# GNN edge convolution in float32: the first edge layer in four row tiles, the self-connection in the loop's flushes

## What was changed

The first edge layer of four quads is issued as four matmuls of 32 rows of weights and inputs each, on four row groups of the array, into four PSUM banks, once per half turn; before, one matmul of 128 rows served each quad, two quads ahead. The input rows are padded to 32, so the edge lengths take twice the bytes. SiLU, second layer and products use the four banks in turn. The self-connection products leave the prologue; each flush stages the chunk's columns of `h`, runs one matmul more and one VectorE pass more. In the prologue the early rows' centring, transposes and ReLU are pipelined, VectorE scales the early rows in place of ScalarE, and short matmuls on ones are put between the steps of TensorE. In the last quad of a turn VectorE builds parts of the next selection matrix between the tiles. The cut diff:

```diff
@@ -62,13 +63,15 @@
 HOTS = len(HOT_CUTS) - 1
+SEL_PARTS = (range(0, 2), range(2, 3), range(3, TQ))
 LAST_ORDER = (TQ - 1,) + tuple(range(TQ - 1))
...
 WARM_END = 1
+FILL = 4
 ROUND_UP = 0.51
-assert BODY * BASIS_ROWS == P
+assert GROUP * BASIS_ROWS == P and BODY == 2 * GROUP and BASIS <= BASIS_ROWS
 assert QUADS % BODY == 0 and SLOTS == BODY and EARLY < AHEAD < SLOTS
@@ -146,14 +149,17 @@
         xn = sb("xn", [P, CHUNKS, FEAT])
-        h_t = sb("h_t", [P, CHUNKS, P])
+        h_all = sb("h_all", [P, SLOTS_C, P])
+        h_t = h_all[:, LEAD:, :]
+        self_scale = sb("self_scale", [P, SLOTS_C])
+        h_stage = sb("h_stage", [P, 2, P])
         y_sb = xn
-        fc1_sb = sb("fc1_sb", [P, BODY, P])
-        len_sb = sb("len_sb", [P, (TURNS + 1) * QE])
+        fc1_sb = sb("fc1_sb", [P, P])
+        len_sb = sb("len_sb", [P, 2, QE])
         idx_sb = sb("idx_sb", [P, TILES + AHEAD * TQ], i32)
@@ -180,16 +186,14 @@
-        fc1_ps = [pb(f"fc1_ps{i}") for i in range(2)]
-        w_ps = [pb(f"w_ps{i}") for i in range(2)]
+        edge_ps = [pb(f"edge_ps{i}") for i in range(GROUP)]
         agg_ps = [pb(f"agg_ps{i}") for i in range(2)]
...
         flush_ps = pb("flush_ps")
-        last_ps = [flush_ps, w_ps[0]]
+        last_ps = [flush_ps, edge_ps[2]]
         rows_ps = win_ps[:, 0:FEAT]
         iota_ps = [a[:, NK * WIN:(NK + 1) * WIN] for a in agg_ps]
-        y_ps = w_ps + agg_ps
-        self_ps = [flush_ps, win_ps, agg_ps[1]]
+        xt_ps, y_ps = edge_ps[0:2], edge_ps[2:4] + agg_ps
@@ -297,12 +299,11 @@
-            def load_lengths(turn, done):
-                cols = bass.ds(turn * QE, QE)
-                sp.dma_start(len_sb[:, cols], lengths[:, cols]).then_inc(done, 16)
+            def load_lengths(half, turn):
+                cols = bass.ds((turn * 2 + half) * QE, QE)
+                sp.dma_start(len_sb[:, half, :], lengths[:, cols]).then_inc(s_len[half], 16)
             sp.sem_inc(s_out, 16)
-            sp.sem_inc(s_len, 16)
             sp.dma_start(idx_sb[:, :], src_idx).then_inc(s_idx, 16)
@@ -311,10 +312,11 @@
             sp.dma_start(dst_sb[:, :], dst_tiles).then_inc(s_dst, 16)
-            sp.dma_start(fc1_sb[:, :, :], fc1_w).then_inc(s_fc, 16)
-            load_lengths(0, s_len_first)
+            sp.dma_start(src_sb[:, :], src_rows[:, 0:P]).then_inc(s_src, 16)
+            sp.dma_start(fc1_sb[:, :], fc1_w).then_inc(s_fc, 16)
+            for half in range(2):
+                load_lengths(half, 0)
             sp.dma_start(ea_sb[:, TILES:, :], edge_at[:, TILES:, :]).then_inc(s_ea_first, 16)
-            sp.dma_start(src_sb[:, :], src_rows[:, 0:P]).then_inc(s_src, 16)
@@ -328,8 +330,9 @@
                     turn = r * TURNS + b
-                    sp.wait_ge(s_len, turn * 16 + 16)
-                    load_lengths(b + 1, s_len)
+                    for half in range(2):
+                        sp.wait_ge(fc1_done, turn * BODY + GROUP * (half + 1))
+                        load_lengths(half, b + 1)
                     sp.wait_ge(hot_apart, turn * HOTS + HOTS)
@@ -441,36 +444,25 @@
             relu(len(GROUPS) - 1)
-            for g in range(len(GROUPS), len(COL_GROUPS)):
-                if g == len(COL_GROUPS) - 1:
-                    act.wait_ge(s_src, 16)
-                    one_hot(0, 0)
+            ng = len(GROUPS)
+            centre(ng)
+            act.wait_ge(s_src, 16)
+            one_hot(0, 0)
+            for g in range(ng + 1, len(COL_GROUPS)):
                 centre(g)
...
                     deviations(CHUNKS, EARLY * TQ, 2)
-                relu(g)
...
-            def early_rows(q):
...
-                c, n = COL_GROUPS[len(GROUPS) + q]
-                act.wait_ge(s_y, len(GROUPS) + q + 1)
-                for k in range(n):
-                    last = nc.scalar.activation(y_early[:, c + k - CHUNKS, 0:FEAT],
-                                                y_ps[(len(GROUPS) + q) % 4][:, k * P:(k + 1) * P],
-                                                ACT.Copy, scale=y_scale[:, c + k:c + k + 1])
-                last.then_inc(s_early, 1)
...
-            def silu(i):
-                nc.scalar.activation(h_sb[:, i, :], fc1_ps[i][:, :], ACT.Silu,
+                relu(g - 1)
+            nc.scalar.preload_act_table(ACT.Silu)
+            relu(len(COL_GROUPS) - 1)
...
+            def silu(j):
+                nc.scalar.activation(h_sb[:, j % 2, :], edge_ps[j % GROUP][:, :], ACT.Silu,
                                      scale=C_FC1).then_inc(silu_done, 1)
-            act.wait_ge(s_scaled, 1)
-            for q in range(EARLY):
-                early_rows(q)
-                if q == 1:
-                    nc.scalar.preload_act_table(ACT.Silu)
-                    act.wait_ge(fc1_done, 1)
-                    silu(0)
+            act.wait_ge(fc1_done, GROUP)
+            silu(0)
+            silu(1)
@@ -484,11 +476,12 @@
-                        act.wait_ge(fc1_done, step + 2)
-                        silu((j + 1) % 2)
...
                         act.wait_ge(y_free, step + BODY + AHEAD + 1 - EARLY)
                         stage(bass.ds((b * BODY + j + AHEAD) * TQ, TQ), (j + AHEAD) % SLOTS)
...
+                        if j % GROUP < GROUP - 2:
+                            act.wait_ge(fc2_done, step + 2)
+                            silu(j + 2)
@@ -499,6 +492,12 @@
                             one_hot(0, turn * HOTS + HOTS)
...
+                        if j % GROUP == GROUP - 1:
+                            act.wait_ge(fc1_done, step + 1 + GROUP)
+                            act.wait_ge(fc2_done, step + 2)
+                            silu(j + 1)
+                            silu(j + 2)
@@ -634,40 +635,36 @@
                         ALU.is_equal, ALU.mult)
-                last.then_inc(sel_done, 1)
...
-            scales(CHUNKS, EARLY * TQ, y_early[:, :, FEAT], 2)
-            dve.sem_inc(s_scaled, 1)
+                if part[-1] == TQ - 1:
+                    last.then_inc(sel_done, 1)
...
             build_sel(TILES, 0, iota)
+            nc.vector.tensor_copy(self_scale[:, LEAD:], y_scale[:, 0:CHUNKS]).then_inc(s_blank, 1)
+            scales(CHUNKS, EARLY * TQ, y_early[:, :, FEAT], 2)
...
-            for g, (c, n) in enumerate(GROUPS):
-                dve.wait_ge(s_self, g + 1)
-                ps = self_ps[g % 3]
-                for k in range(n):
-                    last = nc.vector.scalar_tensor_tensor(
-                        x_sb[:, c + k, :], ps[:, k * P:(k + 1) * P], y_scale[:, c + k:c + k + 1],
-                        x_sb[:, c + k, :], ALU.mult, ALU.add)
-                last.then_inc(s_skip, 1)
-                if g == len(GROUPS) - 2:
...
-                    dve.wait_ge(s_skip, g + 1)
-                    nc.vector.memset(agg_ps[1][:, 0:NK * WIN], 0.0).then_inc(agg_done, 1)
...
-            dve.wait_ge(s_zero, 6)
-            dve.wait_ge(s_ea, 16)
+            def early_rows(g):
...
+                c, n = COL_GROUPS[g]
+                dve.wait_ge(s_y, g + 1)
+                nc.vector.tensor_tensor(
+                    columns(y_sb, c, n), y_ps[g % 4][:, 0:n * P].rearrange("p (c f) -> p c f", f=FEAT),
+                    y_scale[:, c:c + n].unsqueeze(2).to_broadcast([P, n, FEAT]), ALU.mult).then_inc(s_early, 1)
...
+            for g in range(ng, len(COL_GROUPS)):
+                early_rows(g)
             dve.wait_ge(s_early, EARLY)
-            dve.wait_ge(s_skip, len(GROUPS))
+            nc.vector.memset(agg_ps[1][:, 0:NK * WIN], 0.0).then_inc(agg_done, 1)
             for places in iota_ps:
...
             last.then_inc(s_iota, 1)
+            dve.wait_ge(s_zero, 6)
+            dve.wait_ge(s_ea, 16)
             dve.wait_ge(s_iota, 1)
@@ -687,6 +684,7 @@
                 dve.sem_inc(waits_met, 1)
+                nc.vector.tensor_copy(h_stage[:, half, :], h_all[:, bass.ds(c, 1), :].rearrange("p o f -> p (o f)"))
                 nc.vector.tensor_copy(stage_sb[:, :, half, :],
@@ -704,12 +702,16 @@
                 nc.vector.scalar_tensor_tensor(
+                    rows, ps[:, P:2 * P], self_scale[:, bass.ds(c, 1)], rows,
+                    ALU.mult, ALU.add).then_inc(skipped, 1)
+                dve.wait_ge(skipped, n)
+                nc.vector.scalar_tensor_tensor(
                     rows, ps[:, 0:P], attr_all[:, bass.ds(c, 1)], rows,
...
             dve.sem_inc(flushed, 2)
-            dve.wait_ge(s_blank, 2)
+            dve.wait_ge(s_blank, 5)
             with nc.vector.Fori(0, rounds) as r:
@@ -735,15 +737,15 @@
                                                              min_val=0, max_val=SLOTS_C * P - WIN)
-                        if j == 0:
...
+                        if j == 2:
                             last_base = nc.vector.value_load(base_row[0:1, QUADS:QUADS + 1],
                                                              min_val=0, max_val=SLOTS_C * P - WIN)
+                        if j == 3:
```

(143 more changed lines are left out.)

## What the kernel has to compute

```python
h = relu(layernorm(x))
s = attr * (h @ W_sc) / sqrt(32)          # self-connection, per irrep
y = attr * (h @ W_l1) / sqrt(32)          # table of rows that edges gather
w = silu(edge_length_embedded @ W_fc1 / sqrt(10)) @ W_fc2 / sqrt(100)   # 10 -> 100 -> 128
feat = products(w, y[edge_src], edge_attr)                # 256 numbers per edge
agg = segment_sum(feat, edge_dst) / sqrt(16)
z = attr * (agg @ W_l2) / sqrt(64)
out = x + sin(pi/8) * s + cos(pi/8) * z
```

## The kernel as it stood

| | before |
|---|---|
| device time, median of 3 runs (range) | 529.84 us (529.2 to 529.99) |
| profiled execution: its own time, its span | 530.34 us, 528.2 us |
| PE busy | 509.2 us, 96% |
| PE weight loads busy | 451.0 us, 85% |
| POOL busy | 384.7 us, 73% |
| DVE busy | 373.0 us, 71% |
| ACT busy | 261.0 us, 49% |
| chain that ended last | PE 68%, POOL 14%, issue 6%, DVE 5%, DMA 3% |
| mean granted TensorE clock | 0.984 of full speed |

### Profiler output for the unedited kernel

The page is one execution under the profiler, slowest core; times in us unless marked ns, Lnnn a source line. Parts: engine busy times, 40 slices in busy tenths (PEclk is TensorE's granted clock), DMA queues, the critical chain, the costliest instruction groups (busy, mean ns, idle before and its releaser), DMA issues.

```text
span 528.2 us, 13114 instructions
## 1 busy us (share of the span) xinstructions
PE 509.2 (96%) x3791; PEld 451.0 (85%) x3791; DVE 373.0 (71%) x1165; ACT 261.0 (49%) x708; POOL 384.7 (73%) x409
## 2 busy tenths in 40 slices
PE   7798999999999999999999999999999999999997
PEld 6777888888888988889898898888888878888885
DVE  8956876777668677676686777767767577567666
ACT  8675526436355265364453652644635535436422
POOL 7674777777777777777777777777777777777771
PEclk8878999999999999999999999999999999999999
DMA  9841223231232232322312322223223123223221
GB/s 245 239 131 31 52 62 79 60 83 51 59 80 55 55 84 57 82 54 55 84 50 60 79 55 68 72 57 82 54 55 84 50 60 80 54 56 83 52 57 35
DMA packets 28447, 38.82 MB, mean 73 GB/s; under 512 B 7550, under 2 KB 19710, under 8 KB 28438
## 3 DMA queue, kind: packets, MB, share of 16 engines
q0 software_dynamic: 12896, 26.44, 19.6%
q1 hardware_dynamic: 15541, 12.27, 8.0%
HBM read 35.21 MB, written 3.47 MB: 73 GB/s over the span
## 4 chain that ended last, share of the span: by engine, by line
PE 68%; POOL 14%; issue 6%; DVE 5%; DMA 3%; DVEq 1%; POOLq 0%; ACT 0%; SPq 0%; ACTq 0%
POOL y_src L373 14%; PE w_ps L881 13%; PE fc_ps L876 13%; PE agg_ps L951 12%; PE agg_ps L947 11%; PE win_ps L925 10%; PE flush_ps L915 3%; PE agg_ps L964 2%; DMA out_sb<-x_dram 2%; DMA y_src<-y_table,idx_now 1%; PE agg_ps L962 1%; PE flush_ps L910 1%; DVE xn L549 1%; DVE prod L752 1%; PE w_ps L835 1%
## 5 line engine op out<-in xcount | busy, mean ns | idle before, releaser
L373 POOL DMA_INDIRECT y_src<-y_table,idx_now x387 | 366.3, 946 | 127.2 <-issue 110.6
L464 ACT ACTIVATE h_sb<-fc_ps 128x512 f32<-128x512 f32 x105 | 62.7, 597 | 210.4 <-PE fc_ps L876 210.4
L630 DVE SCALAR_TENSOR_TENSOR sel<-agg_ps,dst_rel,ea_sb 128x168 f32<-128x168 f32 x416 | 134.4, 386 | 7.4 <-DVE prod L776 3.9
L925 PEld LDWEIGHTS win_ps<-xn,hot 128*128 128x128 f32 x650 | 85.9, 194 | 37.7 <-issue 37.7
L881 PE MATMUL w_ps<-c_sb,h_sb 128*128 128x128 f32 x840 | 112.6, 277 | 2.0 <-DVE out_sb L655 2.0
L876 PE MATMUL fc_ps<-len_sb,fc_sb 128*128 (+1 forms) x212 | 109.2, 597 | 0.6 <-issue 0.6
L428 ACT ACTIVATE hot<-src_sb,c_sb 128x128 f32<-128x128 int32 x330 | 105.0, 390 | 9.0 <-PE win_ps L925 8.9
L881 PEld LDWEIGHTS w_ps<-c_sb,h_sb 128*128 128x128 f32 x840 | 102.3, 192 | 2.6 <-issue 2.6
L749 DVE TENSOR_TENSOR prod<-w_ps,y_src 128x256 f32<-128x256 f32 x91 | 38.6, 425 | 91.7 <-DMA y_src<-y_table,idx_now 46.3
L951 PE MATMUL agg_ps<-sel,prod 128*128 128x126 f32 x728 | 103.4, 285 | 0.0
L947 PEld LDWEIGHTS agg_ps<-sel,prod 128*128 128x128 f32 x728 | 89.5, 192 | 15.3 <-issue 13.1
(11 more groups left out here) (104 smaller groups left out, 328.5 us busy)
## 6 DMA issues: line engine op xcount, KB each, us to landing
y_src<-y_table,idx_now POOLq DMA_INDIRECT x387
len_sb<-lengths_dram SPq DMA_DIRECT2D x14, 256.0 KB
out_dram<-out_sb SPq DMA_DIRECT2D x13, 128.0 KB, 1.9
y_table<-xn SPq DMA_DIRECT2D x6, 256.0 KB, 3.7
src_sb<-src_rows_dram SPq DMA_DIRECT2D x14, 64.0 KB
out_sb<-x_dram SPq DMA_DIRECT2D x1, 832.0 KB, 8.2
ea_sb<-edge_at_dram SPq DMA_DIRECT2D x1, 832.0 KB, 4.8
out_sb<-x_dram SPq DMA_DIRECT2D x1, 512.0 KB, 5.3
```

What stands on the lines that cost most here:

```text
L373: pool.indirect_dma_start(y_src[:, slot, t, 0:FEAT], None, y_table[:, :], bass.IndirectOffsetOnAxis(idx_now[:, slot, t:t + 1], 0),).then_i ...
L464: nc.scalar.activation(h_sb[:, i, :], fc1_ps[i][:, :], ACT.Silu, scale=C_FC1).then_inc(silu_done, 1)
L630: last = nc.vector.scalar_tensor_tensor(sel[:, i, t, :, :], places.unsqueeze(1).to_broadcast([P, NK, WIN]), dst_rel[:, bass.ds(col + t, 1) ...
L925: last = nc.tensor.matmul(rows_ps, hot[:, g % 2, (c - lo) * P:(c - lo + 1) * P], y_sb[:, c, :], start=(c == 0), stop=(c == CHUNKS - 1))
```

## Expected

The prediction took GpSimd's gathers, 1.25 us apart, to set the end. From 529.8 us it took 6.2 for pauses and 2.0 for TensorE's backlog and added 1.0 for the final flush: 522.6 us, range 520.3 to 528.5.

## Measured

New time over old: 1.110, so slower.

The change makes the kernel slower: 590.71 us median of five (585.82 to 597.93) against 529.2 us (527.98 to 529.99), a ratio of 1.110 with a 95% interval of 1.107 to 1.114. The profile is that of the 597.93 us, with a span of 596.1 us, so it is read by the turn and not by the total.

The account below looks back on a forecast made before the run.

Parts of the forecast that it names:

- GpSimd's fixed spacing of 1.25 us: Loop: GpSimd's 387 gathers cannot be issued faster than 1.25 us apart, so taking work off TensorE there wins nothing by itself.
- First products at about 40 us: Start of the loop: first products move from 49.55 to about 40 us, before GpSimd wants the slot at about 46.
- both pauses gone: Before the loop is full: GpSimd's idle 1.69 and 5.08 us, where 0.30 is usual, vanish; 1.39 + 4.78 = 6.2 us won.
- Four row tiles side by side: First edge layer: six of eight matmuls a turn, 0.86 us each, vanish from TensorE if the four tiles run in parallel.
- 2.0 us won from TensorE's backlog: Kernel's end: last matmul ends at 521.95 us, though last rows land near 518.9 and need about 1 us; 2.0 us won.
- 1.0 us lost in the last flush: Final flush: a second copy, a fifth matmul and a second pass per chunk add about 1.0 us.
- the prediction's 2.6 us from a gather to its rows: Kernel's end: a gather takes 2.60 us to land, so the last rows are there near 518.9 us.
- A turn of 36 to 37 us by estimate: Loop: a turn estimated at 36 to 37 us.
- thirteen turns of 36.5 us: Loop: thirteen turns from 40 us to 514 leave 36.5 us for each.
- The strongest way to the other side: Loop: VectorE drains four banks twice a turn, engines wait; at 38 us a turn, near 537 us; slower overall: chance 0.10.

## Afterwards

### Why the prediction was wrong

The prediction said 522.6 us in a range of 520.3 to 528.5, and faster with a chance of 0.86. The kernel took 590.7 us, median of five; without the two executions above 597 us it is 586.2 us, and that is compared below.

**The main cause.** Four row tiles fill four PSUM banks, and the next four may start only when VectorE's products have emptied all of them. This ties TensorE and VectorE into one chain twice a turn. The rest of the change lengthens VectorE's part of that chain: two register loads in quads 2 and 3, parts of the next selection matrix ahead of the last product of quad 7, and one copy and one pass more for each flush. TensorE idles longer, and its granted clock is halved in the stretch that follows, where it works alone. A turn grows from 35.67 to 42.43 us, read from an execution of 597.9 us. Neither half does this by itself: with the row tiles alone a turn took 36.40 us and the kernel 530.0; with all of the change but the row tiles it took 36.50 us and the kernel 527.8.

The clock is the larger part. When TensorE's idle time was filled with matmuls whose result is not used, the clock rose from 0.90 to 1.00, the turn fell to 38.72 us and the kernel from 586.2 to 548.3 us. The rest is waiting at full clock. Row tiles alone took 35.5 us in the turns in which their clock stayed at 1.00, no more than the kernel before. Of the 3.2 us between that and 38.72, 0.8 came back when the two register loads went back to quad 0 (539.2 us). About 0.8 are the heavier flushes, by two kernels that differ in the loop only by them and took 37.8 and 36.9 us a turn at one clock, 0.95. About 1.6 are left for the order of quad 7, in which the products alone take 1.2 us longer. Putting only VectorE's order back, the loads and quad 7, gave 540.5 us. With row tiles issued in pairs, so that two banks always stay ahead, a turn took 35.38 us at full clock and the kernel 528.3 us, with all of the additions in it.

**GpSimd's fixed spacing of 1.25 us, so TensorE's work in the loop is worth nothing.** The spacing held: no kernel gathered faster, and in the changed kernel GpSimd still moves at 1.25 us wherever its ring has room. But it no longer set the end there: the last gather started at 551.55 us, 44.6 us before the end, where it had been 11.9.

**First products at about 40 us, and both pauses gone: 6.2 us.** It held: 38.81 us, no pause up to 48 us. In the kernel without row tiles the last gather started 4.45 us earlier; the table had landed 1.2 us later there (first gather at 28.34 us against 27.15 before), and that took most of the rest.

**Four row tiles side by side, 0.86 us saved for each of six matmuls.** It held: four tiles took 1.14 us at full clock where one matmul took 0.86, and over the whole kernel the first layer's matmuls fell from 109.2 to 37.4 us. The Trainium skill, "TensorEngine Tiling (Array Packing)", Performance Considerations and Restrictions and Gotchas, warns that tiling "speeds up TensorE but not PSUM evacuation" and that different row tiles write to different PSUM banks. Both show here: VectorE's passes over a bank took 425 and 548 ns before and 425 and 547 ns after, and the four tiles took four banks at once.

**The end: 2.0 us won from TensorE's backlog, 1.0 us lost in the last flush.** Wrong. From the start of the last gather to the end it is 11.9 us before, 11.8 with the row tiles alone, which should have won the backlog, and 13.9 in the changed kernel without row tiles. In that last one, with the prediction's 2.6 us from a gather to its rows, these are there near 514.4 us, and VectorE, then in the middle of quad 7 with parts of a selection matrix between its tiles, ends its last product at 517.5. The backlog was VectorE's as well, and the new order lengthens it: from the last gather to the end of the last product it is 5.7 us in place of 4.1. In place of 1.0 us won, 2.0 us were lost.

**A turn of 36 to 37 us by estimate.** This step failed, and it decided the outcome: a turn took 42.43 us. It was the right quantity, as thirteen turns of 36.5 us were what the time had room for. But the estimate has no sum behind it. The prediction doesn't mention the register loads, the new order of quad 7, what the flushes add in the loop, or the clock. The first three brought the turn to 38.72 us at full clock, and the clock brought it to 42.43. Before, TensorE was busy for all of a 35 us window of the loop and the clock was 1.00; in the changed kernel it stood idle for 50 of 420 us, and the clock was 0.90.

**The strongest way to the other side.** It named the right mechanism, the two engines that wait for each other, with 38 us a turn and 537 us. At full clock, with the idle time filled, 38.72 us and 548.3 were measured, near it. With the clock it was 42.43 us a turn, and a chance of 0.10 was too little. Its price came near without the right reason, though: at full clock the waiting alone cost no more than the row tiles saved, and what it made dear was the work that the change adds to VectorE.

Not settled: the share of quad 7's order beyond the 1.2 us that its products show, since no run changed it alone; the sum above takes it that the shares add up. Nor is it shown what in the placing of TensorE's idle time lowers the clock. From 60 to 480 us TensorE was busy for 393 us with the idle time filled, at a clock of 1.00, and for 407 us with the row tiles in pairs, at 0.97, so the mean busy time does not tell.

### What to carry to other kernels

Where VectorE has room, moving work onto it is cheap only as long as some buffer stays ahead: the same additions cost 0.8 us a turn with banks ahead (36.50 against 35.67), and with all of them emptied at once 3.2 us at full clock (38.72 against 35.5) and 6.0 with the clock (42.43 against 36.40). When a change makes two engines take turns, write out one turn of both in order and add it up, with every register load and copy in it, before counting what one of them saves. And don't take over the full TensorE clock from the profile before: price an added idle stretch with the work behind it at half speed as well.

### What the runs showed of the hardware

- The granted clock fell to one half (1.2 of 2.4 GHz) where the longest wait of its matmuls for VectorE's products was 1.9 us; from 204 to 210 us it stayed there though TensorE was busy throughout, and the clock cost 3.7 us a turn in that profile (42.43 against 38.72). The Trainium skill, "TensorE: Matmul & The Clock Gate", Part 1, says that the clock is gated to one of two rates by how busy the array has been. The trace agrees: only 0.50, 1.00 and mixtures of them were seen.
- Matmuls that compute nothing of use made the kernel 38 us faster (586.2 to 548.3), by filling waits.
- With the four row tiles alone, turns at a clock of 1.00 took 35.5 us and turns at 0.95 took 36.9 us.
- A load of one register from memory on VectorE ahead of its products showed as 0.7 to 0.8 us of idle time: 1.68 us with two of them after a flush's copies, 0.92 with one; and 0.68 us ahead of quad 3 with two, none with one.
